# One-hots of edges in a graph layer: compared by VectorE per step, in place of transposed by TensorE and copied by ScalarE

## The diff under test

VectorE writes each step's `hotf` itself, with one comparison of a row of node numbers (`iota_b`, bfloat16) with the step's column of local destinations (`dcol`, a float32 copy of `dloc`, kept for the whole phase). The transpositions (`turn_hot`) and the copies (`take_hot`) are gone. `hot_t` has 5 buffers in place of 7, freed by the queries in place of the transpositions, and its first columns are kept apart for the factors (`first`, 3 columns), at the time each is made.

```diff
-HB_N = 7
+HB_N = 5
+FIRSTS = 3
+        dcol = eb("dcol", [P, STEPS])
-        first = eb("first", [P, 1])
+        first = eb("first", [P, FIRSTS])
...
             dve_at["dloc"] = c.n
+            c(v.tensor_copy(dcol[:, :], dloc[:, :]))
...
             def node_hot(m):
                 v.wait_ge(s_dr[m % 2], 16 * (m // 2 + 1))
-                b_tr.wait(v, m - HB_N)
+                a_q.wait(v, 4 * (m - HB_N) + 3 if m >= HB_N else -1)
                 v.tensor_scalar(hot_t[:, m % HB_N, :], d_row[:, m % 2, :], part[:, 0:1], None, ALU.is_equal).then_inc(a_hot.sem, 1)
+                if m % (CQ // 2) == 0:
+                    a_hot.wait(v, m)
+                    k = m // (CQ // 2)
+                    c(v.tensor_copy(first[:, k % FIRSTS:k % FIRSTS + 1], hot_t[:, m % HB_N, 0:1]))
+
+            def lane_hot(g):
+                if not 0 <= g < QUADS:
+                    return
+                b_mm.wait(v, 2 * (g - HF_N) + 1)
+                for u in range(4):
+                    ins = v.tensor_scalar(hotf[:, g % HF_N, u, :], iota_b[:, :], dcol[:, 4 * g + u:4 * g + u + 1], None, ALU.is_equal)
+                ins.then_inc(b_hf.sem, 1)
...
                     factor_rows(rows_due)
-                    v.tensor_copy(first[:, :], hot_t[:, rows_due * CS // 8 % HB_N, 0:1])
...
                 take_sums(o, 0)
+                lane_hot(2 * o - 10)
...
                 take_sums(o, 2)
+                lane_hot(2 * o - 9)
...
-            def take_hot(g):
-                b_tr.wait(act, g // 2)
-                b_mm.wait(act, 2 * (g - HF_N) + 1)
-                at = g % 2 * 4 * P
-                act.activation(hotf[:, g % HF_N, :, :], turn_ps.bitcast(BF16)[:, at:at + 4 * P].rearrange("p (u c) -> p u c", u=4), ACT.Copy).then_inc(b_hf.sem, 1)
...
-                for g in (2 * a + 2, 2 * a + 3):
-                    if g < QUADS:
-                        take_hot(g)
...
-            def turn_hot(o):
-                b_hf.wait(pe, 2 * o - 1)
-                for u in range(8):
-                    ins = pe.transpose(turn_ps.bitcast(BF16)[:, u * P:(u + 1) * P], hot_t[:, o % HB_N, u * P:(u + 1) * P], identb[:, :])
-                ins.then_inc(b_tr.sem, 1)
...
-                    if i == TURN_SLOT and 0 <= o - TURN < OCTS:
-                        turn_hot(o - TURN)
```

More of the change, by code:

```diff
@@ L46 @@
 REL_SLOT = 1
-TURN_SLOT = 2
 TURN = 4
@@ L471, in build @@
             Count(sem(n)) for n in ("m_st", "m_sc", "m_dif", "m_exp", "m_et", "m_w", "m_rhs", "m_f", "m_fc"))
-        b_tr, b_hf, b_wv, b_half, b_mm, b_acc = (Count(sem(n)) for n in ("b_tr", "b_hf", "b_wv", "b_half", "b_mm", "b_acc"))
+        b_hf, b_wv, b_half, b_mm, b_acc = (Count(sem(n)) for n in ("b_hf", "b_wv", "b_half", "b_mm", "b_acc"))
         s_xre = [sem(f"s_xre{i}") for i in range(2)]
@@ L923, in factors @@
                 m_f.wait(v, ch - 1)
-                v.tensor_tensor(fdif[:, :], task_bank(("factor", ch))[:, 0:H], first[:, :].to_broadcast([P, H]), ALU.mult).then_inc(m_fc.sem, 1)
+                v.tensor_tensor(fdif[:, :], task_bank(("factor", ch))[:, 0:H], first[:, ch % FIRSTS:ch % FIRSTS + 1].to_broadcast([P, H]), ALU.mult).then_inc(m_fc.sem, 1)
             def rescale(ch, tile):
```

## The program it belongs to

```python
Q, K, V = projections of the normalised nodes          # (N, 4 heads, 64)
rel = rel_w[edge_relations]
mod_k = K[src] + 0.2 * rel[:, None, :]
scores = jnp.einsum('ehd,ehd->eh', Q[dst], mod_k) / D ** 0.5
seg_max = jax.ops.segment_max(scores, dst, num_segments=N)
ex = jnp.exp(scores - seg_max[dst])
denom = jax.ops.segment_sum(ex, dst, num_segments=N)
w = ex / denom[dst]
agg = jax.ops.segment_sum(w[:, :, None] * V[src], dst, num_segments=N)
```

## Where the time went without the edit

| | before |
|---|---|
| time, median of 3 runs | 1166.27 us (1163.27 to 1175.1) |
| time of the profiled execution | 1166.78 us |
| its span in the trace | 1165.0 us |
| VectorE (DVE) busy in the span | 890.0 us, 76% |
| TensorE (PE) busy | 998.0 us, 86% |
| ScalarE (ACT) busy | 661.7 us, 57% |
| GpSimd (POOL) busy | 722.2 us, 62% |
| mean granted TensorE clock | 0.938 of full speed |

### Its profile

One profiled execution on the slowest core, in us unless ns is written; L12 is line 12 of the kernel. 1 busy time (PEld: TensorE's weight loads), 2 busy tenths in 40 slices (PEclk: granted clock), 3 DMA queues, 4 the chain that ended last, 5 costly groups with the idle time before them and its releaser, 6 DMA issues.

```text
span 1165.0 us, 23897 instructions
## 1 busy us (share of the span) xinstructions
PE 998.0 (86%) x7032; PEld 806.3 (69%) x7033; DVE 890.0 (76%) x1856; ACT 661.7 (57%) x2365; POOL 722.2 (62%) x714
## 2 busy tenths in 40 slices
PE   8987777887788787788878789968999999999996
PEld 3445555666566566666656576746999999999996
DVE  5676999999999999999999988995444444444442
ACT  5643568898898989899898765752111111111110
POOL 4547667777777777777777386614455554445553
PEclk8998978999999999999899989768999999999998
DMA  7247878878888887888888730275535437544332
GB/s 225 109 125 221 257 240 259 271 238 269 264 266 264 255 274 242 266 265 267 261 256 266 222 116 10 93 254 143 144 63 133 115 64 200 138 117 100 56 51 27
DMA packets 112993, 215.77 MB, mean 185 GB/s; under 512 B 19403, under 2 KB 57211, under 8 KB 112891
## 3 DMA queue, kind: packets, MB, share of 16 engines
q0 software_dynamic: 47488, 132.68, 40.6%
q1 hardware_dynamic: 59973, 80.16, 21.3%
q10 hardware_dynamic: 5430, 1.73, 0.7%
HBM read 191.96 MB, written 22.54 MB: 184 GB/s over the span
## 4 chain that ended last, share of the span: by engine, by line
DMA 24%; DVE 21%; issue 19%; PE 17%; POOL 15%; ACT 2%; DVEq 1%; POOLq 0%; ACTq 0%
DMA out<-room,slot_i 20%; POOL ring L630 13%; DVE ring L879 5%; DVE ring L873 3%; DMA ring<-kv_table,src_idx 3%; PE qe_ps L1918 3%; DVE acc L891 2%; PE qe_ps L1648 2%; DVE score L885 2%; PE bank L1927 2%; PE bank L1770 2%; PE bank L1648 2%; PE qe_ps L1835 1%; ACT wv L1500 1%; POOL ring L689 1%
## 5 line engine op out<-in xcount | busy, mean ns | idle before, releaser
L630 POOL DMA_INDIRECT ring<-kv_table,src_idx x440 | 423.8, 963 | 148.7 <-issue 125.5
L1500 ACT ACTIVATE wv<-ring,wgt 128x64 f32<-128x64 f32 x1628 | 406.3, 339 | 2.3 <-PE bank L1770 1.8
L1730 PE MATMUL qe_ps<-q,hot_t 128*128 x1320 | 196.9, 286 | 107.5 <-DVE ring L879 106.2
L1730 PEld LDWEIGHTS qe_ps<-q,hot_t 128*128 128x128 bf16 x1320 | 119.1, 101 | 159.3 <-issue 137.2
L695 POOL DMA_INDIRECT out<-room,slot_i x64 | 117.1, 1830 | 154.6 <-DMA out<-room,slot_i 95.9
L1619 ACT ACTIVATE act<-qe_ps 128x512 f32<-128x512 f32 x64 | 38.2, 597 | 296.7 <-PE bank L1918 150.3
L1918 PEld LDWEIGHTS qe_ps<-xg_t,ring 128*128 128x128 f32 x1536 | 181.3, 192 | 7.0 <-issue 2.9
L1918 PE MATMUL qe_ps<-xg_t,ring 128*128 128x128 f32 x1536 | 182.1, 275 | 3.1 <-DVE ring L1231 2.3
L1770 PE MATMUL bank<-wv,hotf 128*128 128x260 f32 x588 | 163.7, 407 | 7.5 <-DVE acc L891 7.5
L879 DVE TENSOR_TENSOR ring<-ring,qe_ps 128x512 f32<-128x512 f32 x220 | 148.3, 675 | 0.2
L873 DVE TENSOR_TENSOR ring<-ring,bank 128x1024 f32<-128x1024 f32 x110 | 133.1, 1210 | 13.6 <-DMA ring<-kv_table,src_idx 13.3
(11 more groups left out here) (339 smaller groups left out, 1462.5 us busy)
## 6 DMA issues: line engine op xcount, KB each, us to landing
ring<-in_w SPq DMA_DIRECT2D x48, 512.0 KB, 5.6
t_row<-t_rows SPq DMA_DIRECT2D x55, 256.0 KB
d_row<-d_rows SPq DMA_DIRECT2D x55, 256.0 KB, 5.6
ring<-kv_table,src_idx POOLq DMA_INDIRECT x440, 5.0
kv_table<-ring SPq DMA_DIRECT2D x25, 256.0 KB, 2.0
out<-acc SPq DMA_DIRECT2D x26, 128.0 KB, 1.7
x_table<-ring SPq DMA_DIRECT2D x26, 128.0 KB, 1.9
ring<-in_x SPq DMA_DIRECT2D x12, 256.0 KB, 9.2
```

What stands on the lines that cost most here:

```text
L630: pool.indirect_dma_start(ring[:, u, place(g) * D:(place(g) + 2) * D], None, kv_table, bass.IndirectOffsetOnAxis(ap=src_idx[:, 4 * g + u:4 ...
L1500: ins = act.activation(wv[:, g % WV_N, u, h, 0:HD], v_rows(g)[:, u, h * HD:(h + 1) * HD], ACT.Copy, scale=w[:, col:col + 1])
L1730: ins = pe.matmul(q_ps[p % AHEAD][:, u * D:(u + 1) * D], hot_t[:, p // 4 % HB_N, hot_cols(p, u)], tile_of(q3, q_tiles[p % 4])[:, k * D:(k ...
```

## Expected

VectorE was taken to bound the edge phase: 440 comparisons at 0.20 us add 88 us, 80 net of slack, and 1166 plus 80 is 1246 us, range 1222 to 1273. Nothing was counted for work taken off TensorE and ScalarE.

## On the chip

The edit cost 7.1% of the run time.

The changed kernel takes 1251.3 us (median of 10 runs, 1249.46 to 1253.98) against 1166.02 us for the kernel before (10 runs, 1163.27 to 1176.79): a ratio of 1.0712, with a 95% interval of 1.0679 to 1.0744. The change made the kernel 7% slower, by about 85 us. The profiled execution took 1252.85 us, with a span of 1250.4 us.

A forecast was written before the change was run, and what follows sets the result against it.

The forecast's parts named there:

- VectorE bounds the edge phase, the gathers come close: Edge phase: VectorE busy 99.3 and 98.1 us of 100; gathers 80 and 79 per stretch, about 10.0 us per oct.
- The work taken from TensorE and ScalarE counts for nothing: Edge phase: eight transpositions and two copies fewer per oct save no time, since neither engine ends the oct.
- 0.20 us for each comparison, 0.13 of it fixed and 0.07 for 128 elements at two per cycle: VectorE, edge phase: estimated price of each new 128x128 comparison, eight per oct, 440 in all.
- 88 us gross, 80 net, since VectorE has some slack and is not full in the last octs: Edge phase: 440 comparisons at 0.20 us add 88 us; a few us are hidden, leaving 80 us.
- only moves: VectorE, edge phase: copying the first column happens at another time, with no work taken away and no cost counted.
- Strongest way to the other side: Edge phase: comparisons fit in VectorE's slack, fed earlier by relieved TensorE and ScalarE: about 1160 us; within 1% 0.03, faster 0.02.

## Review

### Why the prediction was right

The prediction said 1246 us (1222 to 1273) and slower with a chance of 0.95; measured were 1251.3 us. The main cause of the loss is the 440 comparisons on VectorE, the engine that already filled the edge phase: with the comparisons alone left out, the changed kernel took 1167.7 us, a ratio of 1.0023 (0.9996 to 1.0050) to the kernel before.

- *VectorE bounds the edge phase, the gathers come close.* Right. It was busy for 99.3 and 98.1 us of 100 before and 99.2 after, in two stretches of the phase; the gathers fell from 80 to 69 in 100 us and waited 79 us for VectorE where they had waited 9.
- *The work taken from TensorE and ScalarE counts for nothing.* Right within what was resolved: with the eight transpositions and two copies per oct put back beside the comparisons, into a buffer that nobody reads, the kernel took 1253.2 us in place of 1251.3. By the ratios to the kernel before it is 5 us, with intervals that overlap, so a gain of a few us isn't excluded.
- *0.20 us for each comparison, 0.13 of it fixed and 0.07 for 128 elements at two per cycle.* Right, but for the last octs. Four start within 0.79 us. With 64 columns in place of 128 four took 0.65 us, which puts 0.035 us on 64 elements and 0.13 on the rest. The step that carried this was to read costs from one start to the next and not from durations: the mean duration in the page of the changed kernel, 312 ns, would have given 137 us for the 440.
  The Trainium skill bears on the rate: its page "Advanced Engine Details and Errata", section "VectorE Performance Modes", lists for `tensor_scalar` with both sides in SBUF and even sizes a mode of two elements per cycle whatever the type, and one of four for 16-bit types; for `tensor_tensor` neither of the two. The traces agree: four comparisons that write float32 took 0.14 us less for 256 elements less, where a product needs 0.53 us for 512, and one `tensor_tensor` comparison of 512 took 0.60 us.
- *88 us gross, 80 net, since VectorE has some slack and is not full in the last octs.* The slack was sized rightly, the gross term was too small. Counted from start to start, the 440 comparisons took 94 us. Sixteen of them lie in the last octs beside additions on GpSimd and took 9.5 us, where sixteen others take 3.2; the prediction expected room in just that place. From the start of the last gather to the last addition to `acc` it was 46.6 us before and 60.0 after.
  Two terms were put at nothing. The node comparison went from 0.40 to 0.45 us (55 times, 2.6 us). The copy of the first column, which "only moves", went from 0.06 to 0.19 us with its new wait for the comparison (14 times, 1.8 us). Other instructions took about 3 us less together. So up to the last addition VectorE was busy for 95.7 us more, and its idle time fell by 8.1 us, from 57.8 to 49.7: that makes the 87.6 us by which this addition came later. What follows it took 2 us less.
- *Strongest way to the other side: relieved engines feed VectorE earlier, for 1160 us.* It didn't happen. Between 150 and 600 us VectorE's waits were 4.5 us before, so there was next to nothing to feed earlier. The 8 us of idle time that went away were not due to the relief: with the transpositions and copies put back VectorE's idle time was 50.1 us against 49.7.

### What to carry to other kernels

Before work is moved between engines, price it on the engine that is full in that stage: work taken off engines with 8 to 21% of room returned 2 to 5 us here, and of the 96 us added to the full one all but 8 came out in the time. Price a short instruction by the distance between starts of its neighbours, as a fixed part plus elements over rate. Look also at what another engine does in each stretch: the same comparison took 0.20 us beside gathers and 0.68 us beside additions on GpSimd. Where the fixed part is most of it (0.13 of 0.20 us), one broadcast instruction at half the rate is cheaper than four fast ones (0.60 against 0.79 us), but neither was cheap enough to beat transpositions and copies on engines with room.

### What the runs showed of the hardware

VectorE's comparisons and GpSimd's gathers hold each other up at two places of the gather: at its start, and from about 0.5 to 0.7 us after it. A gather takes 0.94 to 0.95 us and the next starts 1.25 us after it. By where a comparison of 1024 elements (alone 0.47 to 0.48 us) started after the start of a gather, the timelines of the kernel before, the changed kernel, the one with comparisons of 64 columns and the one with one comparison per quad show between 150 and 640 us:

| start after the gather's start, us | comparison, us | gather, us |
|---|---|---|
| 0.01 to 0.34 | 0.47 to 0.48 | 0.94 to 0.95 |
| 0.37 | 0.47 to 0.48 | 0.96 to 0.97 |
| 0.44 to 0.48 | 0.47 to 0.48 | 1.04 to 1.08 |
| 0.52 to 0.55 | 0.65 to 0.67 | 0.94 to 0.95 |
| 0.57 to 0.60 | 0.60 to 0.62 | 0.94 to 0.95 |
| 0.68 to 0.69 | 0.50 to 0.51 | 0.94 to 0.95 |
| 0.77 to 0.92 | 0.47 to 0.48, as a rule | 0.94 to 0.95, as a rule |
| 0.94 to 1.19 | 0.47 to 0.48, as a rule | mostly 0.99 to 1.24 for the next one |
| 1.20 to 1.21 | 0.49 to 0.51 | 0.94 to 0.95 for the next one |

The sum of the first two columns is about 1.19 us in the fourth, fifth and sixth rows: the comparison waits until about 0.71 us into the gather and then takes its 0.48 us. Started a little earlier, the comparison has it first and the gather is late by 0.1 us. The exceptions to "as a rule", and those in gaps of the table, are for the most part 27 comparisons of 0.55 us beside gathers that were late already (1.01 to 1.32 us); there too the comparison had its 0.48 us from 0.23 us before the gather's end. In the row before the last a comparison that starts shortly before a gather makes that gather late, by up to 0.3 us; in the last row it comes too close to the gather, waits a little itself, and the gather is on time.

Changing the length of other instructions shifts the phase between the two engines, and so the node comparison averaged 0.40 us from start to start in the kernel before, 0.45 after, 0.51 with comparisons of 64 columns and 0.55 with one comparison per quad.

GpSimd's additions of 128x256, which come after the gathers, hold the comparisons up in whole. After the first of four, one comparison then goes with each addition: 0.68 us from start to start on both engines, with 128 columns and with 64 alike (four take 2.38 and 2.34 us, where they take 0.79 and 0.65 beside gathers). The `tensor_tensor` comparison of 512 elements kept 0.60 us (0.60 to 0.61) beside gathers wherever it stood, but took 0.68 to 1.13 us for seven of the 110, beside these additions.

The Trainium skill, on its page "SBUF — State Buffer", section "SBUF: two separate sides", says that VectorE in a two-port mode and GpSimd share one pair of ports as an exclusive lock, held for the whole instruction by the one that starts first. The traces agree for the additions, by the 0.68 us on both engines. For a gather they differ, and the measurement decides: a comparison that started 0.01 to 0.34 us after the gather ran at its full speed inside it, and one that started 0.52 us after it waited only until 0.71 us.
